# Decoder attention: units, stacks and shifts taken by halves of the heads

## Chip, core and metric

The kernel runs on one NeuronCore of a Trainium2 chip. The metric is the device time of one execution in microseconds. Before the change the median of three runs is 227.88 us (227.39 to 231.19).

## What is computed

One decoder block on x of 4 batches x 256 positions x 128 features, in float32: self attention with 16 heads of 8 features and relative position embeddings, a layer norm; cross attention with one head against a context of the same shape, a layer norm; a gated network with two hidden layers of 512, a layer norm.

```
scores = einsum(Q, K) / sqrt(8) + einsum(Q, rel_k[clip(j - i, -32, 32) + 32]) / sqrt(8)
attn   = softmax(scores)
ctx    = einsum(attn, V) + einsum(attn, rel_v[clip(j - i, -32, 32) + 32])
x = layernorm(x + ctx @ Wo.T + b_o)
x = layernorm(x + cross_attention(x, ctx_1024))
x = layernorm(x + network(x))
```

## The kernel before

**Units.** The self attention goes in 32 units (`unit`, L293). A unit is one half f of the query positions (128 of 256), one batch b and one group g of four heads: its scores are 128 queries by four times 256 keys. Units 0 to 15 have f = 0; four neighbours are the four head groups of one batch.

**Stacks.** Scores keep float32 accuracy with bf16 operands: queries and keys are cut into three bf16 parts (`cut_projection`, L1276, on VectorE, in the order of `CUTS`, L288), written to DRAM (`write_queries`, `write_keys`) and read back so that pairs of parts lie one above the other in the partitions of `q_st` and `k_st` (`stack_first`, `stack_keys`, `stack_queries`, L327 to L383, six DMAs of 16 rows for each batch of keys or each half of queries). One matmul over 128 partitions then adds up all the products. Rows that no stack fills hold zeros in `q_st` and a pattern in `k_st` (`set_pattern`, on ScalarE for batch 0 and GpSimd for the others). SP issues nearly all the DMAs, in the order of L385 to L400: first stacks, then the loads for the cross attention, the gates, `slide` and w3. ScalarE issues six.

**Two passes.** The first pass (`natural`, L542, TensorE) makes a unit's scores in two pairs of heads, in PSUM banks 0 and 1, and the largest relative score (`table`) in bank 2. `maxima` (L1313, VectorE) reduces them: L1320 twice, L1323 once. After four units, those of one batch, two small operations (L1328, L1330) make the negated row maximum, the shift. It is transposed by TensorE (`turn_shift`), copied by ScalarE (`copy_shift`), cut into three bf16 parts by GpSimd (`cut_shift`), and after four such cuts SP places it through DRAM into rows of `q_st` (`place_shift`, L402). The second pass (`scores`, L567) multiplies again, with the shift as part of the product; its right operand is a flat copy of the queries that GpSimd makes (`flatten`, L1149, three tiles). VectorE adds the relative scores (`add_relative`, L1340), ScalarE takes exponentials (`probabilities`), TensorE multiplies by the values (`values`, L579), in four column blocks of bank 7, which `copy_values`, `turn_values` and `keep_values` take out after every four units.

**Steps between.** `relative` (L520) makes the relative scores of a query half in ten steps of eight matmuls; ScalarE copies each out of PSUM (`copy_relative`, L906, to `R` and `Rx`). With the cross attention's folded weights, keys and values (`fold_weights`, `cross_keys`, `cross_projection`) they use the two bank pairs 3, 4 and 5, 6 in turn; `pair_free` (L502) makes a step wait until the one two before it is copied. The order is written out: TensorE runs `AHEAD` = 22 units of `natural`, and behind each unit one step or two (`steps_behind`, L98: steps start at unit 1, two at units 3, 7 and 11). Then for each q from 0 it runs `scores(q)`, `natural(q + 22)` and `values(q - 2)`, and between them the cross attention of the first half and the relative values. ScalarE, GpSimd and VectorE have loops of their own in the same order; all meet by semaphores. `flatten` waits until the cross values are made, because its tiles lie over the context. Units 16 and 17 are flattened two units late, behind the second shifts.

**Afterwards** come the gated network of the first half and, woven into it, the attention output and the cross attention of the second, then its network (from L806).

## Time and profile before

| | |
|---|---|
| median of three runs | 227.88 us |
| profiled execution | 228.39 us, span 226.6 us |
| TensorE matmuls (PE) | 195.8 us busy, 86% of the span |
| VectorE (DVE) | 156.5 us, 69% |
| ScalarE (ACT) | 126.5 us, 56% |
| GpSimd (POOL) | 92.4 us, 41% |
| mean granted TensorE clock | 0.968 |

Times in the profile are microseconds from the start of the span. PE is TensorE's matmuls, PEld its weight loads, SPq and ACTq the queues that issue DMAs. L12 is line 12 of the kernel before. A share of busy time is an average over stages: what a change in a stage is worth is read from that stage.

### The profile page before, as it was taken

To read this page: it belongs to the slowest core of one execution; us is meant where nothing else is said; L and a number is where in the kernel's file an instruction comes from. 1 tells how busy PE (TensorE), PEld (TensorE's weight loads), DVE (VectorE), ACT (ScalarE), POOL (GpSimd) and SP (SyncE) were. 2 spreads that over 40 slices of the span, in tenths; PEclk is the share of its full clock that TensorE was granted. 3 is DMA by queue.
4 is the path that set the end of the run, shared out by engine and by line. 5 is a ranking of instruction groups with operands and counts; after the bars stand their busy time and mean duration, and the time that the engine had idled before them with its cause. 6 is when DMAs were issued, how large, how long until landed. Compare 5 with 4: busy or idle time off the path is not lost.

```text
span 226.6 us, 4752 instructions
## 1 busy us (share of the span) xinstructions
PE 195.8 (86%) x1874; PEld 142.4 (63%) x1874; DVE 156.5 (69%) x351; ACT 126.5 (56%) x198; POOL 92.4 (41%) x153
## 2 busy tenths in 40 slices
PE   8980998989669896999878868999999999999990
PEld 4640766655637564766556547577777888787890
DVE  6791999999599998643997668669673264672023
ACT  4730278765344565686755787487634945654220
POOL 6108231127268373661799624380574030030003
PEclk9998599999996998899999999999999999999999
DMA  5399657970000000100450005020000000010001
GB/s 166 100 244 231 197 157 215 198 275 17 19 1 3 0 3 3 26 11 7 182 188 3 0 0 189 3 93 0 3 0 0 0 4 0 0 48 0 3 0 46
DMA packets 13774, 14.93 MB, mean 66 GB/s; under 512 B 1592, under 2 KB 11064, under 8 KB 13368
## 3 DMA queue, kind: packets, MB, share of 16 engines
q1 hardware_dynamic: 12696, 13.71, 20.5%
q10 hardware_dynamic: 1056, 0.92, 1.8%
q8 instruction: 15, 0.25, 0.5%
q14 instruction: 7, 0.06, 0.1%
HBM read 12.33 MB, written 2.29 MB: 65 GB/s over the span
## 4 chain that ended last, share of the span: by engine, by line
PE 49%; DVE 29%; POOL 6%; ACT 5%; DMA 4%; issue 4%; SPq 2%; POOLq 0%; DVEq 0%; ACTq 0%
PE ps L734 17%; DVE mq L1320 14%; PE ps L637 5%; PE ps L719 4%; DVE mr L1323 4%; PE ps L595 4%; DVE R L1350 3%; DMA k_st<-k_way 3%; PE ps L575 3%; PE ps L554 2%; PE ps L679 2%; PE ps L758 2%; POOL flat L1157 2%; PE ps L701 2%; POOL silu L1193 1%
## 5 line engine op out<-in xcount | busy, mean ns | idle before, releaser
L1320 DVE TENSOR_REDUCE mq<-ps 128x2 f32<-128x512 f32 x64 | 40.9, 680 | 7.8 <-PE ps L554 7.7
L734 PE MATMUL ps<-hid,h_upper 128*128 128x512 f32 x128 | 41.0, 402 | 1.1 <-issue 0.5
L554 PE MATMUL ps<-k_st,q_st 128*128 128x256 bf16 x128 | 25.1, 297 | 10.7 <-DMA k_st<-k_way 5.8
L734 PEld LDWEIGHTS ps<-hid,h_upper 128*128 128x128 f32 x128 | 23.4, 188 | 7.3 <-DVE hid L1477 1.0
L933 ACT ACTIVATE poth<-ps 128x512 f32<-128x512 f32 x32 | 19.0, 594 | 12.0 <-DVE ps L1347 11.8
L734 PE MATMUL ps<-hid,h_lower 128*128 128x512 f32 x64 | 25.0, 390 | 0.0
L918 ACT ACTIVATE R<-ps 128x1024 f32<-128x1024 f32 x16 | 16.0, 1026 | 14.3 <-PE ps L531 14.3
L1157 POOL COPY flat<-q_st 128x512 bf16<-128x512 bf16 x32 | 22.1, 697 | 4.2 <-PE ps L498 4.2
L554 PEld LDWEIGHTS ps<-k_st,q_st 128*128 128x128 bf16 x128 | 11.2, 121 | 19.5 <-DVE mq L1320 11.7
L575 PE MATMUL ps<-flat,k_st 128*128 128x128 bf16 x256 | 20.5, 225 | 2.5 <-ACT poth L933 2.2
L1350 DVE TENSOR_TENSOR R<-ps,R 128x512 f32<-128x512 f32 x32 | 21.8, 682 | 0.3
L1163 POOL COPY Rx<-poth 128x128 f32<-128x128 f32 x32 | 11.1, 348 | 26.4 <-ACT poth L933 26.2
L1172 POOL TENSOR_SCALAR rstd<-mv 128x2 f32<-128x2 f32 x12 | 3.2, 263 | 45.9 <-DVE mv L1420 45.6
L575 PEld LDWEIGHTS ps<-flat,k_st 128*128 128x128 bf16 x256 | 15.7, 100 | 8.7 <-issue 6.3
L937 ACT ACTIVATE R<-R 128x512 f32<-128x512 f32 x32 | 20.2, 630 | 0.5 <-DVE R L1350 0.4
L1347 DVE TENSOR_TENSOR ps<-ps,Rx 128x128 f32<-128x128 f32 x32 | 9.3, 290 | 13.3 <-PE ps L575 13.3
L595 PE MATMUL ps<-R,vw 128*32 128x128 f32 x256 | 14.3, 297 | 1.4 <-ACT pvc L943 1.3
L595 PE MATMUL ps<-poth,vw 128*32 128x128 f32 x256 | 13.8, 286 | 0.0
L1135 POOL CAST mt<-nmT 32x128 bf16<-32x128 f32 x8 | 3.7, 468 | 24.4 <-ACT nmT L925 24.4
L734 PEld LDWEIGHTS ps<-hid,h_lower 128*128 128x128 f32 x64 | 12.0, 188 | 2.6
L1323 DVE TENSOR_REDUCE mr<-ps 128x4 f32<-128x264 f32 x32 | 13.5, 421 | 0.0
L531 PE MATMUL ps<-q_st,table 128*128 128x128 bf16 x160 | 12.9, 227 | 0.2
(153 smaller groups left out, 401.3 us busy)
## 6 DMA issues: line engine op xcount, KB each, us to landing
k_st<-k_way SPq DMA_DIRECT2D x21, 128.0 KB, 3.5
h_whole<-in_h SPq DMA_DIRECT2D x2, 1024.0 KB, 5.2
q_st<-q_way SPq DMA_DIRECT2D x9, 128.0 KB, 3.3
q_way<-q_part SPq DMA_DIRECT2D x4, 192.0 KB, 3.5
k_way<-k_part SPq DMA_DIRECT2D x4, 192.0 KB, 3.6
slide<-in_relv SPq DMA_DIRECT2D x1, 768.0 KB, 7.5
xT_sb<-in_xT SPq DMA_DIRECT2D x2, 256.0 KB, 3.1
ctx_sb<-in_ctxT SPq DMA_DIRECT2D x1, 512.0 KB, 3.9
```

The costliest lines, as they stand in the source:

```text
L531: last = mm(ps[:, bank + e // 4, e % 4 * P:(e % 4 + 1) * P], table[:, at:at + P], q_st[:, f, :, :, k, :].rearrange("p h e b -> p e h b"), ...
L554: last = mm(ps[:, n % 2, e * S:(e + 1) * S], positions(f, b, h), k_st[:, b, h, :], start=True, stop=True)
L575: last = mm(ps[:, at, k * P:(k + 1) * P], k_st[:, b, h, jh * P:(jh + 1) * P], queries(q, k), start=True, stop=True)
L595: last = mm(ps[32 * k:32 * k + 32, 7, g * P:(g + 1) * P], vw[:, at:at + 32], p, start=(side == 0), stop=(side == 1))
L734: last = mm(ps[:, BANKS[f][o], :], h_part[layer][m][:, c:c + P], hid[f][:, layer, a, k, :], start=(k == 0 and n == 0), stop=(k == NO - 1 a ...
L918: run(to, ps[:, bank:bank + 2, :].rearrange("p n (k e m) -> p m e (n k)", k=4, e=2), ACT.Copy).then_inc(rel_copied, 1)
L933: run(poth[:, q % POTH].rearrange("p k i -> p (k i)"), ps[:, bank_of("unit", q) + 1, :], ACT.Exp, scale=float(DK) ** -0.5).then_inc(exp_ot ...
L937: run(tile, tile, ACT.Exp, scale=float(DK) ** -0.5).then_inc(exp_near, 1)
L1157: gp.tensor_copy(flat[:, q % FLAT], q_st[:, f, K4 * g:K4 * g + K4, :, :, b]).then_inc(flat_done, 1)
L1320: v.tensor_reduce(mq[:, at, h:h + 2], ps[:, n % 2, :].rearrange("p (h j) -> p h j", h=2), AX.X, ALU.max).then_inc(nat_read, 1)
L1323: v.tensor_reduce(mr[:, at, K4 * g:K4 * g + K4], ps[:, 2, 0:K4 * 66].rearrange("p (h r) -> p h r", h=K4), AX.X, ALU.max).then_inc(dist_rea ...
L1350: v.tensor_tensor(tile, ps[:, bank, :].rearrange("p (k i) -> p k i", k=K4), tile, ALU.add).then_inc(near_added, 1)
```

## The change

`unit` is reordered: within a query half f, first the lower eight heads (two groups of four) of all four batches, then the upper eight. So four neighbouring units are two batches with two head groups, and eight are one half of the heads.

- `k_st` lies by halves of the heads. Stacks of the first query half go by halves too, keys of the lower heads of batches 0 and 1 batch by batch, the rest for two batches in one DMA. ScalarE issues 18 of them instead of 6. The keys of batches 2 and 3 are cut and written ahead of the second queries, and the second queries are stacked behind the cross loads.
- The steps behind the units are written out: none behind units 0 to 5, then ten relative steps behind units 6 to 11, fold, keys and values behind 12 to 14, 16 and 17, ten relative steps behind 15 and 18 to 21. Keys and values are made in two parts behind two units.
- A shift belongs to two batches and eight heads: two transposes of 16 rows, one copy of 16 x 256, cuts of 256 elements a row. It is placed after every two cuts instead of every four, and `flatten` waits for its half only, so units 16 and 17 are flattened in turn.
- `add_relative` waits for the ten steps of its own query half; the bias row is added at unit 14 instead of 20.
- `AHEAD` stays 22. `REL_BEHIND` is empty.

The diff, cut to its core:

```diff
@@ -86,23 +86,41 @@
...
+HH = H // 2
...
+STEPS_BEHIND = [[] for _ in range(6)] + [
+    [("rel", 0)],
+    [("rel", 1), ("rel", 2)],
+    [("rel", 3), ("rel", 4)],
+    [("rel", 5)],
+    [("rel", 6), ("rel", 7)],
+    [("rel", 8), ("rel", 9)],
+    [("fold", 0)],
+    [("kT", 0)],
+    [("kT", 1)],
+    [("rel", 10), ("rel", 11)],
+    [("xv", 0)],
+    [("xv", 1)],
+    [("rel", 12), ("rel", 13)],
+    [("rel", 14), ("rel", 15)],
+    [("rel", 16), ("rel", 17)],
+    [("rel", 18), ("rel", 19)]]
...
+REL_BEHIND = {}
...
+PAIRS = [step for steps in STEPS_BEHIND for step in steps if step[0] in ("rel", "fold") or step[1] == 0]
+for at in range(UNITS):
...
+        negm = sb("negm", [P, 2, 2, B, 2, HH])
+        nmT = sb("nmT", [2 * HH, 2, P])
+        nm_rest = sb("nm_rest", [2 * HH, 2, P])
+        mt = sb("mt", [2 * HH, 3, 2, NP, B], BF16)
...
-        CUTS = [("q", 0), ("k", 0), ("q", 1), ("k", 1)]
+        CUTS = [("q", 0), ("k", 0), ("k", 1), ("q", 1)]
...
-            return q // (B * G), q // G % B, q % G
+            return q // (B * G), q // 2 % B, 2 * (q // (2 * B) % 2) + q % 2
...
+        def stack_queries(engine, half, ip):
             engine.wait_ge(q_out[0], 16 * 2)
             engine.wait_ge(zeros_set[0], 1)
+            heads = slice(half * HH, (half + 1) * HH)
...
+                engine.dma_start(q_st[pair_rows(ip, s), 0, heads, ip].rearrange("r h k b -> r h (k b)"),
+                                 q_way[0, ip, Q_FIRST[s]:Q_FIRST[s] + 2].rearrange(
+                                     "m (d h) t -> (m d) h t", h=H)[:, heads]).then_inc(q_stacked[half], 16)
+
+        def stack_keys(engine, half, b, ip):
+            engine.wait_ge(k_out[b], 16)
+            engine.wait_ge(pattern_set[b], half + 1)
+            heads = slice(half * HH, (half + 1) * HH)
             for s in range(SLOTS // 2):
-                engine.dma_start(k_st[pair_rows(ip, s), 0].rearrange("r h j -> r (h j)"),
-                                 k_way[0, K_FIRST[s]:K_FIRST[s] + 2].rearrange("m (d h) t -> (m d) (h t)", h=H)
-                                 ).then_inc(k_stacked[0], 16)
+                engine.dma_start(k_st[pair_rows(ip, s), half, b],
+                                 k_way[b, K_FIRST[s]:K_FIRST[s] + 2].rearrange(
+                                     "m (d h) t -> (m d) h t", h=H)[:, heads]).then_inc(k_stacked[half][b], 16)
+
+        def stack_two(engine, half, b, ip):
+            for batch in (b, b + 1):
+                engine.wait_ge(k_out[batch], 16)
+                engine.wait_ge(pattern_set[batch], half + 1)
+            for s in range(SLOTS // 2):
+                engine.dma_start(k_st[pair_rows(ip, s), half, b:b + 2].rearrange("r b h t -> r b (h t)"),
+                                 k_way[b:b + 2, K_FIRST[s]:K_FIRST[s] + 2].rearrange(
+                                     "b m (d e h) t -> e (m d) b (h t)", e=2, h=HH)[half]
+                                 ).then_inc(k_stacked[half][b], 16)
...
             write_queries(0)
             write_keys(0)
-            stack_first(sp, 0)
-            stack_keys(sp, 1)
+            stack_queries(sp, 0, 0)
+            stack_keys(sp, 0, 0, 0)
+            write_keys(1)
+            stack_keys(sp, 0, 1, 0)
+            stack_two(sp, 0, 2, 0)
+            stack_queries(sp, 1, 0)
+            stack_two(sp, 1, 0, 0)
             write_queries(1)
-            write_keys(1)
-            stack_keys(sp, 2)
-            stack_queries(1)
-            stack_keys(sp, 3)
+            stack_two(sp, 1, 2, 0)
+            stack_two(sp, 1, 2, 1)
             for dst, src in ((ctx_sb[:], ctxT), (xw_sb[:], w_cross), (cols[:], columns),
                              (rows[:], vectors.partition_broadcast(P))):
                 sp.dma_start(dst, src).then_inc(ld_cross, 16)
+            stack_second_queries()
...
+            def place_shift(f, half):
+                sp.wait_ge(negm_cut, 4 * f + 2 * half + 2)
                 for ip in range(2):
-                    sp.dma_start(m_way[f, ip].rearrange("m c t -> c m t"),
+                    sp.dma_start(m_way[f, half, ip].rearrange("m c t -> c m t"),
                                  mt[:, :, ip].rearrange("c m k b -> c m (k b)")).then_inc(shift_out[f], 16)
-                sp.wait_ge(shift_out[f], 16 * 2)
+                sp.wait_ge(shift_out[f], 16 * 2 * (half + 1))
                 sp.wait_ge(rel_ready, REL_GROUPS * (f + 1))
                 for ip in range(2):
-                    sp.dma_start(q_st[SHIFT_ROWS, f, :, ip].rearrange("r h k b -> r h (k b)"),
-                                 m_way[f, ip].rearrange("m (e h) t -> (m e) h t", e=2)).then_inc(shift_placed[f], 16)
+                    sp.dma_start(q_st[SHIFT_ROWS, f, half * HH:(half + 1) * HH, ip].rearrange("r h k b -> r h (k b)"),
+                                 m_way[f, half, ip].rearrange("m (e h) t -> (m e) h t", e=2)
+                                 ).then_inc(shift_placed[f][half], 16)
...
+                    for half in range(2):
+                        pe.wait_ge(q_stacked[half], 16 * N_STACK)
                 if n == REL_GROUPS:
-                    pe.wait_ge(q_stacked[1], 16 * N_STACK)
+                    pe.wait_ge(q_second, 16 * N_STACK)
...
             def turn_shift(n):
+                f, half, pair = n // 4, n // 2 % 2, n % 2
                 pe.wait_ge(negm_done, n + 1)
+                if n == 0:
+                    pe.wait_ge(parts_done, len(CUTS))
                 if 1 <= n < EARLY_SHIFTS:
                     pe.wait_ge(negm_copied, n)
-                turn(ps[0:2 * H, shift_bank(n), 0:P], negm[:, n].rearrange("p e h -> p (e h)"),
-                     ident).then_inc(negm_turned, 1)
+                for e in range(2):
+                    last = turn(ps[0:2 * HH, shift_bank(n), e * P:(e + 1) * P],
+                                negm[:, f, half, 2 * pair + e].rearrange("p e h -> p (e h)"), ident)
+                last.then_inc(negm_turned, 1)
...
+                if f == 0:
+                    half = g // 2
+                    if b == 0 and g % 2 == 0:
+                        pe.wait_ge(q_stacked[half], 16 * N_STACK)
+                    if g % 2 == 0 and (half, b) in ((0, 0), (0, 1), (0, 2), (1, 0), (1, 2)):
+                        pe.wait_ge(k_stacked[half][b], 16 * N_STACK)
+                if u == B * G:
+                    pe.wait_ge(q_second, 16 * N_STACK)
...
-                if g == 0 and u // G > EARLY_SHIFTS:
+                if u % G == 0 and u // G > EARLY_SHIFTS:
                     turn_shift(u // G - 1)
                     pe.wait_ge(negm_copied, u // G)
...
-            pe.wait_ge(parts_done, len(CUTS))
+            pe.wait_ge(parts_done, 3)
...
+            for half in range(2):
+                run(pattern_place(0, half), pattern(), ACT.Copy).then_inc(pattern_set[0], 1)
             upper(0, q_part[:, 0, IMAGE.index(0), :])
             upper(1, k_part[:, 0, IMAGE.index(0), :])
-            upper(2, q_part[:, 1, IMAGE.index(0), :])
+            upper(2, k_part[:, 1, IMAGE.index(0), :])
+            act.wait_ge(proj_ready, len(CUTS))
...
+            stack_queries(act, 0, 1)
+            stack_keys(act, 0, 0, 1)
+            stack_keys(act, 0, 1, 1)
+            stack_two(act, 0, 2, 1)
+            stack_queries(act, 1, 1)
+            stack_two(act, 1, 0, 1)
...
             def copy_shift(n):
                 act.wait_ge(negm_turned, n + 1)
-                if n >= 2:
-                    act.wait_ge(negm_cut, n - 1)
-                run(nmT[:, n % 2, :], ps[0:2 * H, shift_bank(n), 0:P], ACT.Copy).then_inc(negm_copied, 1)
+                if n >= 1:
+                    act.wait_ge(negm_cut, n)
+                run(nmT[:].rearrange("c b i -> c (b i)"), ps[0:2 * HH, shift_bank(n), 0:2 * P],
+                    ACT.Copy).then_inc(negm_copied, 1)
...
-                if u == 17:
+                if u == 18:
...
+            gp.memset(q_st[:, 1].rearrange("p h e k b -> p (h e k b)").bitcast(F32), 0.0).then_inc(zeros_set[1], 1)
...
+            for half in range(2):
+                set_pattern(2, half)
+                set_pattern(3, half)
...
             def cut_shift(n):
+                pair = n % 2
                 pool.wait_ge(negm_copied, n + 1)
-                if n == B:
-                    pool.wait_ge(shift_out[0], 16 * 2)
-                whole, rest = [t[:, n % 2, :].rearrange("c (e k) -> c e k", e=2) for t in (nmT, nm_rest)]
-                parts = [mt[:, m, :, :, n % B] for m in range(3)]
+                if n >= 2 and pair == 0:
+                    pool.wait_ge(shift_out[(n - 2) // 4], 16 * 2 * ((n - 2) // 2 % 2 + 1))
+                whole, rest = [t[:].rearrange("c b (e k) -> c b e k", e=2) for t in (nmT, nm_rest)]
+                parts = [mt[:, m, :, :, 2 * pair:2 * pair + 2].rearrange("c e k b -> c b e k") for m in range(3)]
...
                 if q == 0:
-                    pool.wait_ge(xv_ready, 1)
-                if g == 0 and b == 0:
-                    pool.wait_ge(shift_placed[f], 16 * 2)
+                    pool.wait_ge(xv_ready, 2)
+                if q % (2 * B) == 0:
+                    pool.wait_ge(shift_placed[f][g // 2], 16 * 2)
...
-                if q == 14:
-                    flatten(B * G)
-                if q == 15:
-                    flatten(B * G + 1)
-                if q not in (13, 14) and q + 3 < UNITS:
+                if q + 3 < UNITS:
                     flatten(q + 3)
...
-                if g == G - 1:
+                if u % G == G - 1:
                     dve.wait_ge(dist_read, u + 1)
-                    settle(v.scalar_tensor_tensor(negm[:, at, f, :], mq[:, at, :], -1.0, mr[:, at, :],
+                    half, two, heads = g // 2, slice(at - 1, at + 1), slice(g // 2 * HH, (g // 2 + 1) * HH)
+                    near, far = [negm[:, f, half, b - 1:b + 1, e, :] for e in (f, 1 - f)]
+                    settle(v.scalar_tensor_tensor(near, mq[:, two, heads], -1.0, mr[:, two, heads],
                                                   ALU.mult, ALU.subtract))
-                    v.tensor_tensor(negm[:, at, 1 - f, :], negm[:, at, f, :], far_add[:, at, :],
-                                    ALU.add).then_inc(negm_done, 1)
+                    v.tensor_tensor(far, near, far_add[:, two, heads], ALU.add).then_inc(negm_done, 1)
...
-                if q == 0:
-                    dve.wait_ge(rel_copied, 2 * REL_GROUPS)
+                if q % (B * G) == 0:
+                    dve.wait_ge(rel_copied, (f + 1) * REL_GROUPS)
...
-                if u == 20:
+                if u == 14:
```

## Rows read from the trace of the kernel before

**Rows 1.** The page's part 4: the chain that ended last, by engine.

```profile
PE 49%; DVE 29%; POOL 6%; ACT 5%; DMA 4%; issue 4%; SPq 2%; POOLq 0%; DVEq 0%; ACTq 0%
```

**Rows 2.** Windows: stretch, length, each engine's busy time and instructions, clock, DMA share, GB/s.

```profile
90.00:100.00 10.00, 9.62 (x175) 6.98 (x168) 5.99 (x14) 7.82 (x15) 6.89 (x17) 0.88 0.08 23
```

**Rows 3.** The chain of waits in order of time: start, length, what.

```profile
14.96 7.05 DMA k_st<-k_way
...
22.77 0.70 DVE mq L1320
```

**Rows 4.** A window of one microsecond, columns as in rows 2.

```profile
21.00:22.00 1.00, 0.00 (x0) 0.00 (x0) 0.00 (x0) 0.00 (x0) 0.96 (x2) 0.50 1.03 262
```

**Rows 5.** Timeline of VectorE: start, length, engine, line, operation, count, idle before and releaser.

```profile
41.14 1.28 DVE L1320 TENSOR_REDUCE mq<-ps 128x2 f32<-128x512 f32 x2
...
43.09 1.28 DVE L1320 TENSOR_REDUCE mq<-ps 128x2 f32<-128x512 f32 x2
...
44.63 1.28 DVE L1320 TENSOR_REDUCE mq<-ps 128x2 f32<-128x512 f32 x2
...
61.16 1.29 DVE L1320 TENSOR_REDUCE mq<-ps 128x2 f32<-128x512 f32 x2 [2.49 <-PE ps L554]
...
62.71 0.29 DVE L1347 TENSOR_TENSOR ps<-ps,Rx 128x128 f32<-128x128 f32 x1
...
63.51 1.28 DVE L1320 TENSOR_REDUCE mq<-ps 128x2 f32<-128x512 f32 x2
```

**Rows 6.** Timeline of TensorE, columns as in rows 5.

```profile
24.77 1.04 PE L531 MATMUL ps<-q_st,table 128*128 128x128 bf16 x8
25.61 1.05 PE L554 MATMUL ps<-k_st,q_st 128*128 128x256 bf16 x4
...
34.87 1.07 PE L531 MATMUL ps<-q_st,table 128*128 128x128 bf16 x16
35.78 0.60 PE L554 MATMUL ps<-k_st,q_st 128*128 128x256 bf16 x4
...
37.07 0.27 PE L539 MATMUL ps<-con,negm 128*32 128x128 f32 x1
...
58.78 2.02 PE L498 MATMUL ps<-xw_sb,ctx_sb 128*128 128x128 f32 x16 [1.68 <-issue]
...
61.60 0.62 PE L575 MATMUL ps<-flat,k_st 128*128 128x128 bf16 x8
```

**Rows 7.** The DMA view: issues, queue, count, KB each, median us to landing.

```profile
k_st<-k_way SPq DMA_DIRECT2D x21, 128.0 KB, 3.5
...
m_way<-mt SPq DMA_DIRECT2D x4, 48.0 KB, 1.6
```

**Rows 8.** Timeline of all engines, 14 to 26 us.

```profile
14.76 0.69 DVE L1286 TENSOR_TENSOR q_part<-left,q_part 128x512 bf16<-128x512 f32 x1
...
18.00 3.73 POOL L1105 COPY k_st<-cpat 128x2048 f32<-128x2048 f32 x2 [11.39 <-DVE k_part L1286]
...
21.01 1.08 SPq L373 DMA_DIRECT2D k_way<-k_part  x2
...
25.92 4.78 SPq L332 DMA_DIRECT2D k_st<-k_way  x6
```

**Rows 9.** Timeline of ScalarE.

```profile
36.45 1.93 ACT L918 ACTIVATE Rx<-ps 128x1024 f32<-128x1024 f32 x2
...
53.08 1.05 ACT L1006 ACTIVATE g_upper<-g_whole 128x1024 fp32r<-128x1024 f32 x1
```

**Rows 10.** Timelines of TensorE and VectorE behind unit 24.

```profile
68.64 0.41 PE L563 MATMUL ps<-table,q_st 128*128 128x66 bf16 x4 [0.36 <-ACT nmT L925]
...
70.64 0.30 DVE L1347 TENSOR_TENSOR ps<-ps,Rx 128x128 f32<-128x128 f32 x1 [0.43 <-PE ps L575]
```

**Rows 11.** Timeline of GpSimd: a cut's subtraction, and one of 256 elements.

```profile
32.40 0.45 POOL L1136 TENSOR_TENSOR nm_rest<-nmT,mt 32x128 f32<-32x128 f32 x1
...
71.49 1.40 POOL L1145 TENSOR_TENSOR slide<-slide,rvfar 128x256 f32<-128x256 f32 x2
```

More of the change, by code:

```diff
@@ L88 @@
 AHEAD = 22
+HH = H // 2
 REL_GROUPS = 10
-PAIRS = ([("rel", n) for n in range(2 * REL_GROUPS)] + [("fold", 0), ("kT", 0), ("xv", 0)] +
-         [("unit", q) for q in range(UNITS)] + [("rv", 3), ("rv", 2)])
-def steps_behind(u):
-    first = u - 1 + (u > 3) + (u > 7) + (u > 11)
-    return [step for step in PAIRS[max(first, 0):first + (2 if u in (3, 7, 11) else 1)] if step[0] != "unit"]
+STEPS_BEHIND = [[] for _ in range(6)] + [
[18 more added lines that the diff above has]
+for at in range(UNITS):
+    PAIRS.append(("unit", at))
+    if at in REL_BEHIND:
+        PAIRS.append(("rel", REL_BEHIND[at]))
+PAIRS += [("rv", 3), ("rv", 2)]
 PE_RV = (16, 17)
@@ L1119, in _ @@
             pool.wait_ge(parts_done, len(CUTS))
-            set_pattern(2)
-            set_pattern(3)
+            for half in range(2):
+                set_pattern(2, half)
+                set_pattern(3, half)
             pool.wait_ge(ld_relv, 16 * 2)
```

161 lines of the change are left out of this document (72 added, 89 removed).

## The prediction

> **What bounds the kernel now.** I read the chain of waits on the page first: TensorE holds 49% of the span and VectorE 29% [rows 1]. The windows and the timeline of VectorE say where: from 90 to 100 us TensorE is busy 9.62 of 10 [rows 2], while before that VectorE's maxima follow each other without a gap [rows 5]. So the maxima of the units set the pace up to about 90 us and TensorE after that. The change rewrites the stretch before 63.51 us, where VectorE starts its 23rd unit, and everything behind inherits what is won or lost there.
>
> The head of the chain is a transfer: the last key stack of batch 0 is issued by 14.96 us, takes 7.05 us, and the first maximum starts at 22.77 [rows 3]. Meanwhile the transfers run at their full rate (1.03 of 16 engines, 262 GB/s), TensorE has nothing to do, and its granted clock is 0.50, the 1.2 GHz level [rows 4]. After that VectorE takes 1.54 us for a unit (43.09 to 44.63) and 1.95 for one with its two small negations (41.14 to 43.09), 0.41 more. One large gap stands in it, 2.49 us ahead of the maximum at 61.16, waiting for TensorE; unit 22 begins 2.35 us after unit 21, of which 0.80 (62.71 to 63.51) is the adding of relative scores [rows 5]. Behind that gap are the cross value products, themselves 1.68 us late [rows 6].
>
> **Term 1, the earlier start.** What must land ahead of unit 0 falls from twelve stacks of 128 KB to twelve of 64 KB. As many DMA instructions stand ahead of the last on SP's and ScalarE's queues, so it is still issued by 14.96 us. The trace has no landing of 64 KB. From below, 48 KB land 1.6 us after their issue; from above, 128 KB take 3.5 in the median [rows 7], and 7.05 here. The queue holds half the bytes, so I take 2.7, near the middle of 1.6 and 3.5. With the 0.76 us from landing (14.96 + 7.05 = 22.01) to the first maximum that is 18.4 us: **-4.4 us**. Bounds: 17.3 and 22.77, that is -5.5 to 0. The cut of the second queries is moved behind the keys' and falls into this wait.
>
> One rule speaks against it: the Trainium skill, DMA: Bandwidth & Descriptors, "Rules for kernel authors", wants small transfers coalesced, since near 64 KB one pays mostly overhead. By that rule a half lands no sooner than a whole, 3.5 us; the start is 19.2 and the sum below 0.8 us worse. The 1.6 us of the 48 KB row speaks against its full strength.
>
> **Term 2, VectorE's front.** With nothing in its way VectorE needs, up to unit 22, 21 x 1.54 + 5 x 0.41 + 2.35 = 36.7 us. Now it takes 63.51 - 22.77 = 40.74, so 4.0 are lost, 2.5 of them in the gap. What the new order loses, stretch by stretch:
> - *Units 0 to 5* carry no second step; 4 and 5 need the keys of batches 2 and 3. Their pattern waits for GpSimd, which starts at 18.00 and takes 3.73 for four halves, so 19.9 for the two needed. Their parts are cut third, done at 15.45, and written from there instead of from 21.01; by the 4.9 us that this took until the stacks' issue at 25.92 they are out at 20.4 [rows 8]. About a microsecond until bytes flow (most of the 1.6 of rows 7), 768 KB at 262 GB/s: 24.4, where TensorE wants them at 18.4 + 4 x 1.54 + 0.41 - 0.76 = 24.2. Lost: 0.2, bounds 0 and 1.5.
> - *Units 6 to 11* carry ten relative steps. On TensorE two take 0.91 us (34.87 to 35.78) [rows 6] and fit beside a unit. Their copies are ScalarE's, 1.93 for two [rows 9], more than a unit's 1.54. There are two bank pairs, so a step waits for the copy of the one two before, and the next unit's products stand behind the step. Walked through with these durations, ScalarE idles 0.5 us at units 6 and 9, which have one step each, and units 8, 10 and 11 then end 0.8, 0.1 and 0.2 late. Lost: 1.1.
> - *Units 12 to 17* carry fold, cross keys, cross values in halves of 1.0 (2.02 for both [rows 6]) and one pair of steps: 0.5, and 0.3 for the bias row on VectorE. SP issues the four cross loads by about 34 us, ahead of the second queries' stacks; both have 5 us and more until unit 12 (39 us) and the step at unit 15 (44 us). Lost: 0.8.
> - *Units 18 to 21* carry eight steps and the gate weights' copy. The scores of unit 0 wait for the copy of step 18. From the start of unit 18: 0.95 to its first copy, seven copies 6.75, gate weights 1.05 [rows 9], a shift's copy 0.3 (near the 0.36 that rows 10 wait for one), 0.4 for half the scores (0.31 of 0.62 [rows 6]) with a semaphore, 0.80 for the adding: 10.3. VectorE's own is 4 x 1.54 + 0.41 + 0.80 = 7.4. Lost: 2.9.
>
> Together 0.2 + 1.1 + 0.8 + 2.9 = 5.0 against 4.0: **+1.0 us**. From below, ScalarE's work alone must pass in the last stretch, 9.0 against 7.4, and the bias row: 1.9 lost, -2.1. From above 1.5 at batch 2 and a microsecond for a late cross load: 7.3 lost, +3.3. The old gap does go: the values are done by unit 17, and the first half's shifts are placed about 10 us before their use. What is late next is ScalarE.
>
> **Term 3, two transposes a shift** (0.27 each [rows 6], of 16 rows, for one of 32) and a copy of twice the length. Behind units 23, 27 and 31 the chain may run through them: the distances at 68.64 wait for the shift's copy, and VectorE then waits 0.43 for TensorE at 70.64 [rows 10]. 0.25 at two of the three: **+0.5 us**, bounds 0 and 0.8. GpSimd's cut has 256 elements a row for 128; a subtraction of 256 takes 0.70 (1.40 for two) against 0.45 [rows 11], so a cut of four operations grows by 1 us. It lies beside VectorE's 2.35 us units, with three flat tiles ready; without that cover it costs 1 at each of three places.
>
> **Term 4, unit 16.** The flat copies of the second query half need not be put off by two units. TensorE is busy 9.62 of 10 us there [rows 2]: at most -0.4, I take **-0.1**. Costed at nothing: ScalarE's twelve more DMA issues (its next work is the copy at unit 6), GpSimd's memset of all second queries (twice the length, ahead of batch 1's pattern, which has time), patterns in halves, the values' new addresses. Uncovered, the memset would put off the start by about 1.9 us, one pass of GpSimd over as many elements (3.73 for two) [rows 8].
>
> **Sum.** -4.4 + 1.0 + 0.5 - 0.1 = -3.0. The profiled execution took 228.39 us (span 226.6 and 1.8 around it), 0.5 over the median; so 225.4 for it and **224.9** against the median of 227.88.
>
> **Rivals.** *The backlog stays off VectorE* (chance 0.2): the loss is the 1.9 of the bound, 3.1 less than mine, 221.8. For it: on TensorE two steps and a unit's products fit into 1.54 us. Against it: the copies don't on ScalarE.
> *The clock is low when the steps come* (0.12): units 0 to 5 are products alone, TensorE may fall to 1.2 GHz, and units 6 to 11 run at it. A step at that level took 0.84 us (24.77 to 25.61) against 0.455 [rows 6]: ten cost +3.9, which gives 228.8, slower than before. It decides if the granted clock stays at 0.5 through eight of the ten steps (3.0 / 0.39). Against it: the two steps at 34.87 ran at the full level again, 12 us after the pause ended. The Trainium skill, TensorE: Matmul & The Clock Gate, "Why this matters for your kernels", says that idle gaps between bursts bring the low clock back; rows 4 agree.
> *The halves land no earlier* (0.12), each late behind the others' packets and the keys' write that now goes ahead: start 22.77, lost 4.8 without the wait for batch 2, so +0.8 + 0.4, 229.1. With a start at 20.5 it would be 226.8.
> That the change does nothing can't be, the order is written out; but 22 units in front stood there before.
>
> **Numbers.** Forecast 0.56, its own range 223.3 to 227.2. With bounds and rivals, 222.0 to 229.0 leaves out 2 in 10. Two per cent, about what a measurement can tell from no change, is 4.6 us: below 223.3 lie nearly all of the first rival and a tenth of the forecast, 0.25; above 232.4 only a low clock and a late start together, 0.04; within, 0.71.
>
> **What would show it.** Right: a first maximum near 18.4; TensorE waiting for ScalarE's copies at units 8 to 11 and 19 to 22; unit 22 near 60.1; no gap of 2.49 us. Wrong: a first maximum after 20 us; a clock of 0.5 from unit 6 on; a front of 37 us without waits for copies; TensorE waiting for the cross loads at unit 12.

## The result, and the profile after

The changed kernel takes **226.38 us** in the median of ten runs against 227.91 beside it: a ratio of 0.9939 with an interval of 0.9914 to 0.9963. In a second set of runs it was 226.28 against 228.19, 0.9919 (0.9889 to 0.9949). That is faster by 0.6 to 0.8%, where the forecast of 224.9 was 1.3% faster; the 226.38 us lie inside the forecast's own range of 223.3 to 227.2, but the change is half of the one forecast. Ratios here and in the table below are of executions in the faster of two states; of run 4 these are three of twelve, and its profiled one (229.47 us) is not among them. The profiled execution took 226.39 us (span 224.6) against 228.39 (226.6): 2.0 us less, where the sum said 3.0.

The chain of waits (shares of the span by engine) answers to [rows 1]; VectorE's share of it fell from 29 to 20%, while ScalarE, GpSimd and SP's queue came in:

```profile
PE 44%; DVE 20%; ACT 10%; SPq 9%; POOL 9%; DMA 4%; issue 3%; POOLq 0%; DVEq 0%; ACTq 0%
```

VectorE's timeline (start, duration, engine, line, operation, and in brackets the idle time ahead with what ended it) answers to [rows 3, 5]: the first maxima, those of units 4, 12 and 21, the first adding of relative scores, unit 22, and the last adding that stands beside maxima.

```profile
18.72 1.29 DVE L1379 TENSOR_REDUCE mq<-ps 128x2 f32<-128x512 f32 x2 [0.70 <-PE ps L608]
...
27.12 1.29 DVE L1379 TENSOR_REDUCE mq<-ps 128x2 f32<-128x512 f32 x2 [1.39 <-PE ps L608]
...
41.15 1.29 DVE L1379 TENSOR_REDUCE mq<-ps 128x2 f32<-128x512 f32 x2 [0.15 <-PE ps L608]
...
58.13 1.29 DVE L1379 TENSOR_REDUCE mq<-ps 128x2 f32<-128x512 f32 x2 [1.36 <-PE ps L608]
...
60.59 0.30 DVE L1407 TENSOR_TENSOR ps<-ps,Rx 128x128 f32<-128x128 f32 x1 [0.83 <-PE ps L629]
...
61.40 1.28 DVE L1379 TENSOR_REDUCE mq<-ps 128x2 f32<-128x512 f32 x2
...
87.22 0.67 DVE L1410 TENSOR_TENSOR R<-ps,R 128x512 f32<-128x512 f32 x1
```

The start is 4.05 us earlier (22.77 before), unit 22 only 2.11 (63.51 before), and the adding at 87.22 1.89 (89.11 before). Nothing behind it changes that by more than 0.2. The line of the kernel before:

```profile
89.11 0.67 DVE L1350 TENSOR_TENSOR R<-ps,R 128x512 f32<-128x512 f32 x1
```

So the question lies in the front: where did 1.9 of the 4.05 us go? TensorE's timeline names both places: waits for keys ahead of units 2 and 4, the second the larger, and from unit 18 on waits for ScalarE's copies.

```profile
18.30 0.60 PE L608 MATMUL ps<-k_st,q_st 128*128 128x256 bf16 x4 [1.95 <-DMA k_st<-k_way]
...
21.50 1.04 PE L608 MATMUL ps<-k_st,q_st 128*128 128x256 bf16 x4 [0.60 <-DMA k_st<-k_way]
...
26.47 1.04 PE L608 MATMUL ps<-k_st,q_st 128*128 128x256 bf16 x4 [2.13 <-DMA k_st<-k_way]
...
54.26 0.63 PE L576 MATMUL ps<-q_st,table 128*128 128x128 bf16 x8 [0.29 <-ACT R L978]
...
56.12 0.62 PE L576 MATMUL ps<-q_st,table 128*128 128x128 bf16 x8 [0.65 <-ACT R L978]
...
60.10 0.61 PE L629 MATMUL ps<-flat,k_st 128*128 128x128 bf16 x8 [0.60 <-ACT Rx L978]
```

What stands ahead of unit 4's keys is in the timelines of GpSimd and SP, and in the DMA view of 19 to 24 us (KB each, median us from issue, the instruction on the queue, to landing, when the consumer may go on). GpSimd's patterns start when VectorE's cuts are done; both queues issue their three transfers from 20.27 and 20.29 on; the last leaves about 22 us, and 128 KB need 3.5 to 4.4 from there. The queries of the upper heads are issued from 22.21 us on and share the engines with them: from 21.5 to 26.3 us 1.10 MB moved, at 228 GB/s.

```profile
18.16 4.00 POOL L1168 COPY k_st<-cpat 128x1024 f32<-128x1024 f32 x4 [11.19 <-DVE q_part L1345]
...
20.27 1.84 SPq L382 DMA_DIRECT2D k_st<-k_way  x3
...
k_st<-k_way SPq DMA_DIRECT2D x3, 128.0 KB, 3.5
k_st<-k_way ACTq DMA_DIRECT2D x3, 128.0 KB, 4.4
```

### The profile page after: what moved, and what is told of

The parts are those of the page before. It is cut to its first block, busy times and chain, and to the rows that moved or that the text cites. A ratio compares the mean times of both kernels' runs of the same rounds, so it can differ in the third digit from the quotient of the medians.

```text
span 224.6 us, 4815 instructions
## 1 busy us (share of the span) xinstructions
PE 195.4 (87%) x1882; PEld 143.5 (64%) x1882; DVE 156.6 (70%) x351; ACT 124.8 (56%) x198; POOL 103.5 (46%) x156
## 4 chain that ended last, share of the span: by engine, by line
PE 44%; DVE 20%; ACT 10%; SPq 9%; POOL 9%; DMA 4%; issue 3%; POOLq 0%; DVEq 0%; ACTq 0%
PE ps L788 17%; PE ps L691 5%; DVE mq L1379 5%; PE ps L773 5%; PE ps L649 4%; SPq L382 3%; PE ps L629 3%; DMA m_way<-mt 3%; DVE R L1410 3%; ACT R L978 2%; POOL flat L1220 2%; PE ps L733 2%; PE ps L812 2%; PE ps L755 2%; SPq L417 2%
## 5 line engine op out<-in xcount | busy, mean ns | idle before, releaser
L608 PE MATMUL ps<-k_st,q_st 128*128 128x256 bf16 x128 | 24.3, 303 | 8.0 <-DMA k_st<-k_way 4.7
L608 PEld LDWEIGHTS ps<-k_st,q_st 128*128 128x128 bf16 x128 | 11.9, 119 | 15.8 <-DVE mq L1379 8.4
L978 ACT ACTIVATE R<-ps 128x1024 f32<-128x1024 f32 x16 | 15.4, 1030 | 4.5 <-PE ps L576 4.5
L1198 POOL CAST mt<-nmT 16x256 bf16<-16x256 f32 x8 | 6.1, 758 | 21.1 <-ACT nmT L985 13.6
L985 ACT ACTIVATE nmT<-ps 16x256 f32<-16x256 f32 x8 | 3.0, 370 | 22.5 <-PE ps L588 20.6
L576 PE MATMUL ps<-q_st,table 128*128 128x128 bf16 x160 | 11.9, 218 | 2.0 <-ACT R L978 1.8
```

The costliest lines, as they stand in the source:

```text
L576: last = mm(ps[:, bank + e // 4, e % 4 * P:(e % 4 + 1) * P], table[:, at:at + P], q_st[:, f, :, :, k, :].rearrange("p h e b -> p e h b"), ...
L608: last = mm(ps[:, n % 2, e * S:(e + 1) * S], positions(f, b, h), keys(b, h), start=True, stop=True)
L978: run(to, ps[:, bank:bank + 2, :].rearrange("p n (k e m) -> p m e (n k)", k=4, e=2), ACT.Copy).then_inc(rel_copied, 1)
```

## The experiments

All were timed against the kernel before on the same chip. This table holds them together: the ratio to the kernel before with its interval, and from each trace the start of VectorE's maxima of units 0, 4, 8, 12, 20 and 22 in us.

| kernel | ratio | 0 | 4 | 8 | 12 | 20 | 22 |
|---|---|---|---|---|---|---|---|
| before | 1 | 22.77 | 29.96 | 36.53 | 43.09 | 56.85 | 63.51 |
| changed | 0.9939 (0.9914 to 0.9963) | 18.72 | 27.12 | 33.69 | 41.15 | 55.15 | 61.40 |
| changed, again | 0.9919 (0.9889 to 0.9949) | 18.69 | 26.80 | 33.36 | 40.82 | 54.96 | 61.06 |
| 1 patterns early | 0.9985 (0.9951 to 1.0019) | 19.36 | 28.14 | 34.93 | 42.23 | 56.90 | 62.98 |
| 2 start late | 1.0044 (1.0018 to 1.0070) | 22.00 | 28.57 | 35.14 | 42.60 | 56.94 | 63.17 |
| 3 gate copy early | 1.0022 (0.9985 to 1.0059) | 18.39 | 26.96 | 33.53 | 41.00 | 57.27 | 62.22 |
| 4 steps in loop | 0.9920 (0.9867 to 0.9973) | 18.38 | 26.98 | 33.55 | 41.02 | 59.25 | 63.78 |
| 5 subtractions late | 0.9926 (0.9895 to 0.9957) | 17.83 | 26.76 | 33.75 | 41.05 | 55.64 | 61.33 |
| 6 = 4 and 5 | 0.9844 (0.9807 to 0.9881) | 17.91 | 26.74 | 33.31 | 40.78 | 55.10 | 58.97 |
| 7 batches apart | 0.9970 (0.9934 to 1.0005) | 18.80 | 25.64 | 33.73 | 41.13 | 56.03 | 62.11 |
| 8 shift first | 0.9935 (0.9909 to 0.9962) | 19.86 | 27.19 | 33.78 | 41.22 | 55.20 | 61.46 |
| 9 = 6 and 7 | 0.9884 (0.9846 to 0.9921) | 20.01 | 26.58 | 34.03 | 41.09 | 57.40 | 61.81 |
| 10 = 9, steps later | 0.9822 (0.9775 to 0.9869) | 19.17 | 25.74 | 33.15 | 40.33 | 54.42 | 59.95 |
| 11 = 10 and 8 | 0.9822 (0.9777 to 0.9866) | 18.36 | 24.95 | 32.24 | 40.02 | 55.14 | 59.01 |

Seven of these kernels are alike up to unit 12 (changed, again, 3, 4, 5, 6 and 8). Their first maxima start anywhere from 17.83 to 19.86 us, their unit 4 only from 26.74 to 27.19: the start varies by 2 us from trace to trace, and unit 4 hardly follows it.

**1. Patterns early.** GpSimd sets the lower halves of batches 2 and 3 at 7 to 9 us, ahead of its wait for the cuts.

```diff
             settle(gp.memset(half_pow[:], -0.5))
+            set_pattern(2, 0)
+            set_pattern(3, 0)
             pool.wait_ge(parts_done, len(CUTS))
-            for half in range(2):
-                set_pattern(2, half)
-                set_pattern(3, half)
+            set_pattern(2, 1)
+            set_pattern(3, 1)
```

> GpSimd sets the patterns of batches 2 and 3 (lower heads) right after those of batch 1, about 7 to 9 us, instead of after the last cut. Theory (the keys of batch 2 come late to unit 4 because GpSimd's pattern, done at 20.1 us, releases their stacks at 20.27): the stacks are issued when the key parts have landed, 18.9 to 19.8 (written from 15.56, 2.9 median), unit 4 starts 0.5 to 1.3 us before 27.12, the time falls by 0.5 to 1.3 against the changed kernel's 0.994 of before, to about 0.990. Rival (the landing of the key parts itself releases them at about 20.2): issue and time unchanged, 0.994. Second rival: GpSimd's copies slow VectorE's cuts, which then end later than 18.0: no gain or worse.

The timelines of VectorE and SP in that run:

```profile
7.59 0.77 DVE L1344 CAST q_part<-left 128x512 bf16<-128x512 f32 x1
8.39 1.40 DVE L1345 TENSOR_TENSOR q_part<-left,q_part 128x512 bf16<-128x512 f32 x1
...
21.34 1.83 SPq L382 DMA_DIRECT2D k_st<-k_way  x3
```

The two operations take 0.43 and 0.69 elsewhere: GpSimd's copies held them up by 1.05 us, all later cuts with them, and the transfers left at 21.34 instead of 20.27 although their pattern was long there. In the changed kernel SP waited 0.8 us for the keys' parts to land in DRAM and then 0.6 for the pattern. Here it waited for the parts alone, and the issue came as long behind the last cut of the keys (16.62 to 21.34, against 15.53 to 20.27). So both rivals happened: the cuts ended later, and without the pattern the landing of the parts releases the transfers no sooner. The pattern is not the only bound.

**2. Start late.** Unit 0 waits for batch 1's keys as well.

```diff
+                    if u == 0:
+                        pe.wait_ge(k_stacked[0][1], 16 * N_STACK)
```

> Unit 0 also waits for the keys of batch 1, so the first maximum moves from 18.7 to about 22.0 us, 3.3 later, and nothing else changes. Theory (what the early start wins is partly given back at unit 4, whose keys land at 26.3 whenever unit 0 began): unit 4 starts at about 28.6 instead of 27.1, the loss is 1.5 us, ratio to before about 1.000. Rival (the start passes through in full, and the gain is lost elsewhere): 3.3 us, ratio about 1.008.

```profile
22.00 1.29 DVE L1381 TENSOR_REDUCE mq<-ps 128x2 f32<-128x512 f32 x2 [3.87 <-PE ps L610]
...
28.57 1.28 DVE L1381 TENSOR_REDUCE mq<-ps 128x2 f32<-128x512 f32 x2
```

On VectorE's timeline a start 3.28 us later moves unit 4 by 1.45 and unit 22 by 1.77; the profiled times differ by 1.82 (228.21 against 226.39). Unit 4 follows without a wait. So the changed kernel could have started at 27.12 - 4 x 1.54 - 0.41 = 20.55 and lost nothing: 1.8 us of the 4.05 bought only the wait ahead of unit 4. The times of VectorE are near the theory's (28.6 at unit 4). The ratio of 1.0044 lies between the 1.000 of the theory and the 1.008 of the rival, with neither in its interval: part of the start passes through, and less than half of it by the trace.

**3. Gate copy early.** ScalarE's copy of the gate weights goes from behind unit 18 to behind unit 15.

```diff
-                if u == 18:
+                if u == 15:
                     copy_gate_weights()
```

> ScalarE copies the gate weights behind unit 15 instead of 18, where it idles 1.9 us waiting for GpSimd's cut. Theory (ScalarE's backlog of copies holds TensorE and VectorE back at units 19 to 22): unit 22 begins up to 0.95 us before 61.4 and the time falls by 0.6 to 0.95, ratio about 0.990. Rival (units 19 to 22 wait for something else, GpSimd or TensorE's own work): unchanged, 0.994.

**4. Steps in the loop.** One relative step behind unit 18, two behind 19, one behind 20 and 21, three behind units of the second pass.

```diff
-    [("rel", 12), ("rel", 13)],
-    [("rel", 14), ("rel", 15)],
-    [("rel", 16), ("rel", 17)],
-    [("rel", 18), ("rel", 19)]]
-REL_BEHIND = {}
+    [("rel", 12)],
+    [("rel", 13), ("rel", 14)],
+    [("rel", 15)],
+    [("rel", 16)]]
+REL_BEHIND = {1: 17, 3: 18, 5: 19}
```

> Three of the relative steps of the second query half move from units 18, 20 and 21 into the loop of the second pass, behind scores 1, 3 and 5, with their copies on ScalarE; nothing is left out. Theory (backlog): units 18 to 22 lose 0 to 0.8 us instead of 2.6, and in the loop VectorE's 2.33 us a unit hide a step of 0.46 on TensorE and a copy of 1.0 on ScalarE: the time falls by 1.8 to 2.6, ratio about 0.985. Rival (in the loop a step between two units takes the bank pair and makes each next unit wait for the one just before): three units lose about 0.5 to 1 each, ratio 0.990 to 1.000.

Neither ratio of run 3's expectation came (1.0022 against 0.990 and 0.994). Run 4's 0.9920 lies in its rival's range, but not by that mechanism: in its trace no unit behind unit 22 takes over 0.2 us longer than in the changed kernel. Both runs took the wait of 1.36 ahead of unit 21 away, and both lost it again in one place. VectorE's and GpSimd's timelines, of run 3 and then of run 4:

```profile
54.57 2.20 DVE L1389 SCALAR_TENSOR_TENSOR negm<-mq,mr 128x16 f32<-128x16 f32 x1
56.80 0.54 DVE L1391 TENSOR_TENSOR negm<-negm,far_add 128x16 f32<-128x16 f32 x1
...
54.23 2.50 POOL L1262 TENSOR_TENSOR g_lower<-g_whole,g_upper 128x512 fp32r<-128x512 f32 x2
```

```profile
54.37 4.75 DVE L1389 SCALAR_TENSOR_TENSOR negm<-mq,mr 128x16 f32<-128x16 f32 x1
...
54.19 0.77 POOL L1201 TENSOR_TENSOR mt<-nm_rest,mt 16x256 bf16<-16x256 f32 x1
54.88 2.49 POOL L1262 TENSOR_TENSOR g_lower<-g_whole,g_upper 128x512 fp32r<-128x512 f32 x2
57.33 1.76 POOL L1220 COPY flat<-q_st 128x512 bf16<-128x512 bf16 x3
```

An operation of 16 columns, 0.17 us elsewhere, stood 2.20 and 4.75 us and ended within 0.05 us of GpSimd's run (56.73 and 59.09). In the changed kernel the same subtractions start at 55.23, behind the two small operations, and cost nothing. The Trainium skill, SBUF — State Buffer, "Who interferes with whom", says that a VectorE instruction with two inputs in SBUF contends with GpSimd instructions that read SBUF, and that reductions do not. The traces agree: the reduction of run 3 at 57.27, which reads PSUM, took its 1.27 beside a flat copy.

**5 and 6. Subtractions late**, alone and with run 4's lists: `lower_gate_weights` (read first at 146 us) goes to 99 us, where GpSimd idles. With them runs the changed kernel again.

```diff
-            lower_gate_weights(0)
-            lower_gate_weights(1)
             for q in range(FLAT):
...
+                if q == 16:
+                    lower_gate_weights(0)
+                    lower_gate_weights(1)
```

> The changed kernel itself, beside the kernel before on the same chip, so that the others of this group have it to be held against. Expected: ratio to the kernel before 0.994 as in its first ten runs (0.9914 to 0.9963); in the profile unit 4's maxima near 27.1 us and unit 22's near 61.4.

> GpSimd's two subtractions for the gate weights (1.25 us each, 55.2 in the changed kernel's trace) go behind its flat copy of unit 19 of the loop, near 99 us, where GpSimd stood idle for 2.8 us; they are first read at 146 us. Nothing else moves. Theory (GpSimd's long whole-row operations hold VectorE's two-operand operations in SBUF back, but in the changed kernel's profiled execution they fell between two of them): same profile to 0.3 us in front, the flat copies of units 0 to 2 stand 2.5 us earlier, and the median improves only as far as some executions were hit: ratio to the changed kernel 0.996 to 1.000. Rival (the first flat copy, not ScalarE's copies, is what the first add_relative waited for): add_relative of unit 0 and unit 22 0.8 us earlier, ratio to the changed kernel 0.996 in every execution.

> The edit of the earlier run that spreads the last relative steps (one of them behind unit 18, two behind 19, one each behind 20 and 21, three behind units 1, 3 and 5 of the loop), together with the two subtractions moved to 99 us. Theory (ScalarE's copies are what units 20 to 22 wait for, and the earlier run lost its gain to one VectorE operation of 16 columns that took 4.75 us instead of 0.17 while GpSimd worked from 54.2 to 59.1): that operation takes under 0.8 us, unit 22's maxima start at 59.0 to 60.0 instead of 61.4, ratio to the kernel before 0.983 to 0.988. Rival (the 4.75 us has another cause, or VectorE is held by the flat copies and cuts alone): the operation still takes over 1.5 us, ratio 0.990 to 0.995. Second rival (the steps in the loop cost TensorE and ScalarE there what they save in front): unit 22 near 59.5 but unit 10 of the loop no earlier than 86.5, ratio 0.990 to 0.994.

Run 6, VectorE and GpSimd:

```profile
54.65 0.53 DVE L1392 TENSOR_TENSOR negm<-negm,far_add 128x16 f32<-128x16 f32 x1
55.10 1.28 DVE L1380 TENSOR_REDUCE mq<-ps 128x2 f32<-128x512 f32 x2
...
58.97 1.27 DVE L1380 TENSOR_REDUCE mq<-ps 128x2 f32<-128x512 f32 x2
...
54.51 1.81 POOL L1220 COPY flat<-q_st 128x512 bf16<-128x512 bf16 x3
```

Alone the edit moves nothing (unit 22 at 61.33): the flat copies were not what the first adding waited for. With the lists, unit 22 starts at 58.97, 2.1 to 2.4 us earlier than in the changed kernel, with no wait for TensorE behind unit 12: 0.9844, 224.7 us. So the loss of units 18 to 21 was ScalarE's copies, as the prediction had it, and in its profiled execution run 4 had thrown the gain away on GpSimd's subtractions (the intervals of runs 4 and 6 overlap by 0.0014).

**7. Batches apart.** Batch 2's keys are stacked ahead of batch 3's instead of with them; unit 6 waits for batch 3.

```diff
-            stack_two(sp, 0, 2, 0)
+            stack_keys(sp, 0, 2, 0)
+            stack_keys(sp, 0, 3, 0)
```

(on ScalarE's queue likewise)

> The keys of batches 2 and 3 of the first half of the heads are stacked by two sets of transfers, batch 2 first, instead of one set for both; unit 6 waits for batch 3. 384 KB stand ahead of unit 4 in place of 768 KB; three more issues of 0.6 us on SP's and on ScalarE's queue. Theory (unit 4's keys are late by their bytes: in the changed kernel 1.75 us from the issue to the first bytes, then 768 KB in 3.3 us, then 1 us): unit 4's maxima start at 25.4 to 25.9 instead of 27.1, its wait of 1.39 us goes to 0.3 or less, unit 22 0.8 to 1.4 us earlier, ratio to the changed kernel 0.994 to 0.997. Rival (the transfer takes its 6 us whatever its bytes, because others in flight hold it up): unit 4 at 26.8 or later, and unit 8 or 12 later for the three further issues, ratio 1.000 to 1.004.

```profile
25.64 1.28 DVE L1381 TENSOR_REDUCE mq<-ps 128x2 f32<-128x512 f32 x2
...
31.17 1.29 DVE L1381 TENSOR_REDUCE mq<-ps 128x2 f32<-128x512 f32 x2 [0.84 <-PE ps L609]
...
29.70 1.01 PE L577 MATMUL ps<-q_st,table 128*128 128x128 bf16 x8 [0.34 <-DMA q_st<-q_way]
...
31.59 1.89 PE L577 MATMUL ps<-q_st,table 128*128 128x128 bf16 x16
```

Unit 4 came at 25.64 without a wait, as the theory said, so its keys were late by the transfers that stood with them: the 64 KB of batch 2 landed in 2.4 and 2.6 us (medians of the two queues) instead of 3.5 and 4.4. But the ratio did not follow, and by unit 12 (41.13 against 41.15) all was given back. Two things took it. The next set, the second half's queries, left three issues later and landed at 29.7, where relative step 0 waits 0.34 for it. And TensorE's granted clock was 0.50 until 33 us in this trace: step 0 and the two behind it held TensorE for 0.80 and 1.69 us, against 0.46 and 0.92 in the changed kernel at 1.00. Behind unit 12 another 0.7 went: the write of the first shifts left SP's queue at 42.75 instead of 40.43, and unit 19 waited 1.15.

**8. Shift first.** The write of the first shifts (`m_way`) goes ahead of the loads of the gate weights, `slide` and w3 on SP's queue; with the late subtractions.

```diff
-            sp.dma_start(g_whole[:, W1:W2], w1).then_inc(ld_gates, 16)
...
-            sp.dma_start(w3_sb[:], w3.rearrange("(k p) o -> p k o", p=P)).then_inc(ld_w3, 16)
             def place_shift(f, half):
...
+                if f == 0 and half == 0:
+                    sp.dma_start(g_whole[:, W1:W2], w1).then_inc(ld_gates, 16)
...
+                    sp.dma_start(w3_sb[:], w3.rearrange("(k p) o -> p k o", p=P)).then_inc(ld_w3, 16)
                 sp.wait_ge(shift_out[f], 16 * 2 * (half + 1))
```

> The changed kernel with the two subtractions at 99 us, and SP's write of the first pair of shifts (m_way) issued ahead of the four weight loads instead of behind them; the relative steps stay where the change put them. In the changed kernel that write landed at 47.45, GpSimd's next cut and behind it ScalarE's shift copy waited for it, and ScalarE stood idle 1.87 us at 49 to 50.9 with its copies back to back from there to 60.9. Theory A (that idle time is where ScalarE's lateness at units 20 to 22 comes from): the wait is under 0.3 us, the waits of VectorE before unit 21 and before the first add (1.36 and 0.83) shrink to under 1 in sum, unit 22's maxima start at 59.9 to 60.6 instead of 61.3, ratio to the changed kernel 0.993 to 0.996. Theory B (it is the number of copies that stand behind units 18 to 21 that counts, whatever came before): unit 22 at 61.0 to 61.4, ratio to the changed kernel 0.998 to 1.002.

```profile
49.62 0.38 ACT L986 ACTIVATE nmT<-ps 16x256 f32<-16x256 f32 x1 [0.55 <-PE ps L589]
51.16 1.03 ACT L964 ACTIVATE v_nat<-ps 128x1024 f32<-128x1024 f32 x1 [1.17 <-PE ps L542]
52.33 1.94 ACT L979 ACTIVATE R<-ps 128x1024 f32<-128x1024 f32 x2
...
58.19 1.29 DVE L1381 TENSOR_REDUCE mq<-ps 128x2 f32<-128x512 f32 x2 [1.36 <-PE ps L609]
```

ScalarE's wait of 1.87 us for GpSimd is gone, but waits for TensorE of 0.55 and 1.17 stand in its place: the copies of the steps behind unit 18 start at 52.33, for 52.26 in the changed kernel. Unit 21, at 58.19, waits 1.36 us as before, and unit 22 starts at 61.46. So the late write cost the changed kernel nothing, and unit 22 is where theory B had it. That the number of copies counts is shown by run 6 and not by this run, which left ScalarE as late as it was.

**9 and 10. Joined**: run 9 is run 6 with the batches apart. Run 10 also puts every step one unit later.

```diff
-STEPS_BEHIND = [[] for _ in range(6)] + [
+STEPS_BEHIND = [[] for _ in range(7)] + [
...
-    [("rel", 15)],
-    [("rel", 16)]]
+    [("rel", 15)]]
-REL_BEHIND = {1: 17, 3: 18, 5: 19}
+REL_BEHIND = {1: 16, 3: 17, 5: 18, 7: 19}
```

> The two edits joined that moved unit 22 (224.7) and unit 4 (25.6 instead of 27.1): spread relative steps with late subtractions, and batches 2 and 3 stacked apart. Theory (unit 4's gain is given back by the next transfers: the second half's queries then land at 29.7, where relative step 0 stands in TensorE's order ahead of unit 8): unit 12 at 41.0 to 41.3 and unit 22 at 58.9 to 59.3, as without the split; ratio to the kernel before 0.983 to 0.987. Rival (the gain is kept once VectorE's end of the front has no waits): unit 22 at 57.5 to 58.2, ratio 0.977 to 0.981.

> The same, with every relative step, fold and cross step one unit later (the first behind unit 7 instead of 6), relative steps 16 to 19 behind units 1, 3, 5 and 7 of the loop. Theory (relative step 0's wait for the second half's queries is what gives unit 4's gain back): no wait at unit 7, unit 8 at 32.2 to 32.6, unit 12 at 39.6 to 40.3, unit 22 at 57.5 to 58.2, ratio to the kernel before 0.976 to 0.981. Rival (the second half's keys are late as well, since their transfers were pushed back by three issues): unit 8 waits 0.8 us or more for them, unit 22 at 58.6 to 59.2, ratio 0.982 to 0.987.

Run 9 shows a chain of four engines, in the timelines of GpSimd, ScalarE, TensorE and VectorE; the line of VectorE ahead of them is unit 8:

```profile
34.03 1.29 DVE L1382 TENSOR_REDUCE mq<-ps 128x2 f32<-128x512 f32 x2 [0.80 <-PE ps L609]
...
50.98 0.75 POOL L1200 CAST mt<-nmT 16x256 bf16<-16x256 f32 x1 [10.66 <-DMA m_way<-mt]
...
54.28 0.37 ACT L987 ACTIVATE nmT<-ps 16x256 f32<-16x256 f32 x1 [5.34 <-POOL mt L1203]
...
55.61 0.62 PE L577 MATMUL ps<-q_st,table 128*128 128x128 bf16 x8 [2.35 <-ACT v_nat L965]
...
57.40 1.29 DVE L1382 TENSOR_REDUCE mq<-ps 128x2 f32<-128x512 f32 x2 [2.57 <-PE ps L609]
```

The issues added at 20 us pushed the shift's write to 43.04 us, 2.6 later than in the changed kernel; it landed at 50.9, and unit 20 waited 2.57. Neither expectation held: unit 12 at 41.09 fits the theory, unit 22 is 2.5 us and more later than it. In the front this trace parts what run 7 could not: TensorE's granted clock was 1.00 from 28 us on and step 0 ran without a wait, yet unit 8 waited 0.80, and unit 4's gain was gone by unit 12 again. Run 10 names what unit 8 waits for, the second half's keys, as its rival said (0.77 on VectorE):

```profile
32.73 0.60 PE L608 MATMUL ps<-k_st,q_st 128*128 128x256 bf16 x4 [1.47 <-DMA k_st<-k_way]
...
42.42 1.29 DVE L1381 TENSOR_REDUCE mq<-ps 128x2 f32<-128x512 f32 x2 [0.46 <-PE ps L608]
```

What limits units 4 to 8 is the whole row of stacks. Unit 12 of run 10 is 0.8 us earlier than in the changed kernel (40.33), but its steps stand one unit later, and unit 13 pays: it starts at 42.42, for 42.70 in the changed kernel and 42.32 in run 6. Then unit 21, which the next expectation calls unit 20, waited 1.57 for the same late write.

**11. The same with the shift's write first.**

> The last kernel of the group before (batches apart, relative steps one unit later, late subtractions) with the write of the first pair of shifts ahead of the four weight loads. There that write, landing at 49.9, held GpSimd, behind it ScalarE's shift copy (3.13 us), behind it TensorE's relative steps and unit 20 (1.57 us). Theory (with ScalarE's copies spread, the late write is the next thing in the way, though with the changed kernel's list it cost nothing): ScalarE's wait under 0.5 us, unit 20 waits under 0.4 us, unit 22's maxima at 57.9 to 58.6 instead of 59.95, ratio to the kernel before 0.973 to 0.979. Rival (another wait of like size stands behind it): unit 22 at 59.3 to 60.0, ratio 0.981 to 0.986.

```profile
54.01 0.62 DVE L1392 SCALAR_TENSOR_TENSOR negm<-mq,mr 128x16 f32<-128x16 f32 x1
54.67 0.55 DVE L1394 TENSOR_TENSOR negm<-negm,far_add 128x16 f32<-128x16 f32 x1
55.14 1.27 DVE L1382 TENSOR_REDUCE mq<-ps 128x2 f32<-128x512 f32 x2
...
59.01 1.27 DVE L1382 TENSOR_REDUCE mq<-ps 128x2 f32<-128x512 f32 x2
```

Units 20 and 21 no longer wait for TensorE, but unit 22 starts at 59.01, between the two expectations, and no earlier than in run 6. Its lead on run 6 is 0.76 us at unit 12, but 0.22 at unit 13, where the later steps come in (42.10 against 42.32). The 0.43 us of lead at unit 19 (52.36 against 52.79) went as GpSimd's flat copies held the two small operations ahead of unit 20, 1.17 us instead of 0.71. Its ratio of 0.9822 is that of run 6 within the intervals. Runs 6, 10 and 11, 224.7, 224.8 and 223.7 us, beat both kernels.

## Why the prediction was wrong

- **Term 1, the earlier start:** -4.05 measured, -4.4 forecast. The keys of unit 0 (64 KB each) landed 2.8 us after their issue, forecast 2.7; those of the kernel before (128 KB each) took 5.3 and 5.5 on the two queues (medians). The first maximum came at 18.72, between my 18.4 and the 19.2 that follows from a half landing no sooner than a whole; as kernels with the same front start from 17.83 to 19.86, the start alone can't tell the two apart, and the landings can. The Trainium skill, DMA: Bandwidth & Descriptors, "Rules for kernel authors", has mostly overhead in transfers under 64 KB. What I drew from that, a half that lands no sooner than a whole, was too strong for 64 KB here: halves landed 2.5 us sooner.
- **Term 2, VectorE's front: the step that failed.** Forecast +1.0, measured 63.51 - 61.40 = 2.11 kept of 4.05, so +1.9 (+1.6 in the second trace of the changed kernel). Within it the stretch *units 0 to 5* failed: "Lost: 0.2, bounds 0 and 1.5" became 1.83 up to unit 6 (11.48 us from 18.72 to 30.20, where 6 x 1.54 + 0.41 = 9.65 are needed; 1.54 in the second trace). Of it 1.48 lie ahead of unit 4, and 0.35 ahead of unit 2, whose wait for the keys of batch 1 was put at nothing. The issue at 20.4 was right (20.27). The landing at 24.4 was not: I let all 768 KB flow from the first issue on at the full rate of [rows 4], but each queue sends three instructions of 0.6 us one after the other, the last needs its own 3.5 to 4.4 us, and the queries behind it took part of the rate (228 GB/s for 1.10 MB). The products of unit 4 started at 26.47. That row stood in [rows 7], 3.5 for 128 KB, and I had used it in term 1 alone. Run 7 shows that the bytes sent together count; how the delay divides between the row of issues and the shared rate is not shown. The other stretches were near: units 6 to 11 lost 0.89 (1.1 forecast), 12 to 17 0.64 (0.8), 18 to 21 2.56 (2.9).
- **What stood behind that mis-sized row:** I priced an earlier start at its full length without asking from when on the later transfers could follow it. Run 2 shows that about 1.8 us of it could not be used, and runs 7, 9 and 10 that mending unit 4 alone moves the wait to the next stacks.
- **Term 3, two transposes a shift:** from unit 22 to the adding at 87.22, 25.82 against 25.60 before: +0.2 instead of +0.5. That this is near is luck. All of it lies at unit 24 (3.31 against 3.08 us), in a stretch at the low clock: from 64 to 74 us the mean granted clock was 0.83 in both traces. In the second trace of the changed kernel it was 0.66, and the same stretch took 26.64, 1.04 more than before and beyond the bound of 0.8; in run 8, with the same transposes, it was 1.00, unit 24 took 2.37 and the stretch 24.88. What the transposes cost apart from the clock is not shown; at the full clock unit 24 takes 0.04 more than its neighbours.
- **Term 4:** from there to the adding at 104.74, 17.52 against 17.60: -0.1 as forecast, but the second trace has 17.58, so this size can't be told from none.
- The sum of the measured terms is -4.05 + 1.94 + 0.22 - 0.08 = -2.0, the difference of the two profiled executions; with the second trace of the changed kernel it is -4.08 + 1.63 + 1.04 - 0.02 = -1.4. The medians differ by 1.5 and 1.9. The profiled execution before lay 0.5 above its median and the changed one on it, which is the difference between 2.0 and the 1.5 beside it.
- **The rivals.** *The backlog stays off VectorE* did not come: 2.19 of waits for TensorE at unit 21 and the first adding; run 6 shows what it is worth, 2.1 to 2.4 us. *The clock is low* came in its first half: the granted clock was 0.50 from 19 to 29 us. It was 1.00 again from 30 to 41 us, and relative step 0 took its 0.46 (30.49 to 30.95). That it came back ahead of step 0 is luck: in run 1 it was 0.50 until 32 us, in run 7 until 33. *The halves land no earlier* did not come. TensorE's waits for copies came as named, 0.29 and 0.28 at 34.68 and 40.27 us and more of them from unit 18 on; the gap of 2.49 is gone; unit 22 came at 61.40 and not at 60.1.

## What to carry to other kernels

A stage that is fed by a row of transfers starts as early as the first lands but runs no faster than the last: before pricing an earlier start, walk the later transfers through at their own issue and landing times, and find the start from which on no consumer waits. A landing is counted from the last issue of its set. Moving work between engines changes what stands beside what: here an edit that was worth 2.1 us showed nothing until GpSimd's long operations were taken from beside VectorE's short ones. And before the length of a stage is compared between two traces, their granted clocks in it are: here units 22 to 31, which no edit was aimed at, differ by up to 1.9 us.
